# Halved and regrouped part loads, shared expert's weights first, one weighing moved to VectorE

**Profile.** The page is one execution under the profiler, slowest core; times in us unless marked ns, Lnnn a source line. Parts: engine busy times, 40 slices in busy tenths (PEclk is TensorE's granted clock), DMA queues, the critical chain, the costliest instruction groups (busy, mean ns, idle before and its releaser), DMA issues. The chain is left out here.

```text
span 1626.0 us, 21744 instructions
## 1 busy us (share of the span) xinstructions
PE 1395.3 (86%) x7738; PEld 784.8 (48%) x7738; DVE 996.2 (61%) x1942; ACT 639.7 (39%) x1366; POOL 409.7 (25%) x424
## 2 busy tenths in 40 slices
PE   4388989799679959895899999998999888979998
PEld 2123333566423345563466666668344345653443
DVE  5478876552458956235798999863344566544444
ACT  3544545332134334221576777651422203214221
POOL 1233334155210004541434343410400001114000
PEclk9589999699889979897899999997999988959999
DMA  4301100501233232103111111102000020020000
GB/s 107 82 22 41 33 10 2 233 14 34 79 92 110 58 142 92 34 28 110 34 27 29 32 27 27 30 13 68 1 1 0 7 68 1 1 68 0 7 6 13
DMA packets 42118, 72.48 MB, mean 45 GB/s; under 512 B 10717, under 2 KB 23614, under 8 KB 40470
## 3 DMA queue, kind: packets, MB, share of 16 engines
q1 hardware_dynamic: 39330, 65.96, 13.3%
q0 software_dynamic: 2688, 5.21, 1.1%
HBM read 48.57 MB, written 14.29 MB: 39 GB/s over the span
## 5 line engine op out<-in xcount | busy, mean ns | idle before, releaser
L1888 ACT ACTIVATE prob<-sc,nmax 128x512 f32<-128x512 f32 (+3 forms) x256 | 131.6, 526 | 12.4 <-DVE nmax L1937 11.9
L1949 DVE TENSOR_SCALAR prob<-prob,inv 128x512 f32<-128x512 f32 (+3 forms) x256 | 127.4, 550 | 3.4
L2337 ACT ACTIVATE pt<-st 128x512 f32<-128x512 f32 (+1 forms) x192 | 90.2, 522 | 99.0 <-PE st L2248 73.1
L465 DVE TENSOR_TENSOR su<-sg,pu 128x512 f32<-128x512 f32 x78 | 53.6, 687 | 115.5 <-ACT sg L404 115.5
L1937 DVE TENSOR_REDUCE nmax<-sc 128x2 f32<-128x1024 f32 (+3 forms) x128 | 102.4, 820 | 33.7 <-PE sc L1839 32.9
L1898 ACT ACTIVATE probT<-tp 128x1024 f32<-128x1024 f32 (+1 forms) x96 | 84.7, 882 | 86.3 <-PE tp L1849 86.3
L340 PE MATMUL po<-hid,Wd 128*128 128x512 f32 x208 | 110.5, 613 | 7.6 <-DVE hid L469 7.6
L329 PE MATMUL pa<-xnT,Wg 128*128 (+1 forms) x208 | 108.4, 603 | 4.8 <-ACT su L392 4.1
L404 ACT ACTIVATE sg<-pa 128x512 f32<-128x512 f32 x78 | 46.6, 597 | 164.2 <-PE pg L333 164.2
L330 PE MATMUL pu<-xnT,Wu 128*128 (+1 forms) x208 | 107.6, 599 | 0.0
L693 ACT ACTIVATE sg<-pa 128x366 f32<-128x366 f32 (+1 forms) x88 | 45.8, 520 | 141.3 <-PE pu L617 141.3
(11 more groups left out here) (347 smaller groups left out, 2829.1 us busy)
## 6 DMA issues: line engine op xcount, KB each, us to landing
vb<-v_rows SPq DMA_DIRECT2D x32, 256.0 KB, 5.1
shifted<-plain SPq DMA_DIRECT2D x128, 64.0 KB
Wg<-in_ff_wg SPq DMA_DIRECT2D x2, 2048.0 KB
Wu<-in_ff_wu SPq DMA_DIRECT2D x2, 2048.0 KB
Wd<-in_ff_wd SPq DMA_DIRECT2D x2, 2048.0 KB
outbox<-zeros SPq DMA_DIRECT2D x8, 512.0 KB, 5.6
back<-outbox SPq DMA_DIRECT2D x8, 512.0 KB, 5.8
rows_in<-xn SPq DMA_DIRECT2D x8, 256.0 KB, 4.3
```

The lines of the kernel that those rows point to most:

```text
L1888: ins = nc.scalar.activation(prob[:, s % 3, e, at:at + w], sc[:, s % 2, e, at:at + w], ACT.Exp, bias=nmax[:, s % 3, e, i:i + 1], accum_out ...
L1949: ins = nc.vector.tensor_scalar(p, p, inv[:, s % 3, e, i:i + 1], None, ALU.mult)
L2337: nc.scalar.activation(pt[:, p % 2, e, u * T:u * T + w], st[:, n % 3, 0:w], ACT.Exp).then_inc(expd.sem, 1)
```

**Timings so far.**

| | before |
|---|---|
| median of the runs | 1633.0 us |
| profiled execution, its own time | 1627.83 us |
| its span in the trace | 1626.0 us |
| busy PE / DVE / ACT / POOL | 86% / 61% / 39% / 25% |
| first layer's pipeline of pairs | from 55.53 us to 284 us |
| second layer's norm, weights' loads issued | from 294.16 us |

**Reference program.**

```python
def _L0_attn_a_ref(x, w_attn, w_proj, decay_raw):      # B, T, H, D = 4, 512, 16, 8
    q, k, v = jnp.split(x @ w_attn, 3, axis=-1)        # each then (B, H, T, D)
    causal = jnp.where(idx[None, :] > idx[:, None], NEG_INF, 0.0)
    decay = jax.nn.softplus(decay_raw)
    logw = -jnp.log1p(decay[:, None, None] * jnp.log1p(dist))   # dist = max(i - j, 0)
    scores = einsum('bhqd,bhkd->bhqk', q, k) / sqrt(D) + causal[None] + logw
    y = einsum('bhqk,bhkd->bhqd', softmax(scores), v)
    return y @ w_proj

def _L0_ffn_ref(...):                                  # 7 routed experts, top 2, d_ff 512
    h = _layernorm(x, ln_g, ln_b)
    ...                                                # top 2, slots by a running count, capacity 366
    ye = einsum('ecf,efd->ecd', silu(a) * b, W2)       # routed
    shared = silu(h @ W1s) * (h @ W3s) @ W2s           # every token
    return routed + shared
```

**Patch.** It has six parts. (1) The first batch's parts are loaded in two halves of four pairs, each with its own semaphore, and the stores of batches 2 and 3 come after the maxima of groups 2 and 3 instead of right behind that load. (2) Later batches' parts are loaded behind the maxima of two groups (runs 0 and 1, then run 2) instead of three. (3) Key tile 3 is weighed on VectorE, behind tile 1, and its two mask products on TensorE go; GpSimd keeps tile 2. (4) The softplus sum that the tables need comes after the third batch's cut instead of the fourth's. (5) In the expert layers the shared expert's weights are loaded first, with a semaphore of their own. (6) `ident` is loaded right behind the first quarter of x, and nothing waits for it in the opening.

```diff
-def load_parts(sp, S, b, run, qs, ks, parts_q, parts_k):
+def load_parts(sp, done, b, run, qs, ks, parts_q, parts_k, lo=0, hi=A_PAIRS):
...
+        sp.dma_start(qs[rows, b % 2, lo:hi, :].rearrange("p h t -> p (h t)"),
+                     parts_q[b, e, 0:many, :, lo * T:hi * T].rearrange("c d n -> (c d) n")).then_inc(done.sem, 16)
+        sp.dma_start(ks[rows, b % 2, lo:hi, :].rearrange("p h t -> p (h t)"),
+                     parts_k[b, e, run, :, lo * T:hi * T].unsqueeze(0).broadcast_to([many, A_HD, (hi - lo) * T])).then_inc(done.sem, 16)
...
             sp.wait_ge(cut_stored[0].sem, cut_stored[0].at(PER_STORE))
-            for run in range(len(RUNS)):
-                load_parts(sp, S, 0, run, qs, ks, parts_q, parts_k)
-            send_parts(2)
-            send_parts(3)
-
-            for half in cut_stored:
-                sp.wait_ge(half.sem, half.at(PER_STORE * (B // 2)))
+            for done, lo in ((ahead_half, 0), (loaded[0], A_PAIRS // 2)):
+                for run in range(len(RUNS)):
+                    load_parts(sp, done, 0, run, qs, ks, parts_q, parts_k, lo, lo + A_PAIRS // 2)
             for g in range(GROUPS):
                 send_maxima(g)
-                for nb in range(1, B):
-                    run = g - GPB * (nb - 1)
-                    if run == 0 and nb >= 2:
+                if g in (2, 3):
+                    send_parts(g)
+                nb, step = g // GPB + 1, g % GPB
+                if nb < B and step < 2:
+                    if step == 0:
+
+                        sp.wait_ge(cut_stored[nb % 2].sem, cut_stored[nb % 2].at(PER_STORE * (nb // 2 + 1)))
+                    if step == 0 and nb >= 2:
 
                         sp.wait_ge(crossed.sem, crossed.at(6 * A_PAIRS * (nb - 1)))
-                    if 0 <= run < len(RUNS):
-                        load_parts(sp, S, nb, run, qs, ks, parts_q, parts_k)
+                    for run in ((0, 1), (2,))[step]:
+                        load_parts(sp, loaded[nb % 2], nb, run, qs, ks, parts_q, parts_k)
...
                 if u == 1:
                     for e in range(2):
-                        piece(e, 3, T - P, False, False)
-                    for e in range(2):
-                        mask(e, T - P).then_inc(crossed.sem, 1)
+                        piece(e, 3, T - P, False, True).then_inc(crossed.sem, 1)
...
             def weigh(p):                                   # GpSimd
                 h = 2 * (p % A_PAIRS)
-                for kj, unit in ((3, 1), (2, 2)):
-
-                    pool.wait_ge(expd.sem, expd.at(6 * p + 2 * unit + 2))
-                    column, wd = KEY_AT[kj], T - kj * P
-                    q = pt[:, p % 2, :, column:column + wd]
-                    nc.gpsimd.tensor_tensor(q, q, weight[:, h:h + 2, 0:wd], ALU.mult).then_inc(weighed2.sem, 1)
+                pool.wait_ge(expd.sem, expd.at(6 * p + 6))
+                q = pt[:, p % 2, :, KEY_AT[2]:KEY_AT[2] + 2 * P]
+                nc.gpsimd.tensor_tensor(q, q, weight[:, h:h + 2, 0:2 * P], ALU.mult).then_inc(weighed2.sem, 1)
...
-            dve.wait_ge(expd0.sem, expd0.at(3))
-            nc.vector.tensor_tensor(softplus[:, :], softplus[:, :], dt[:, :], ALU.add).then_inc(expd0.sem, 1)
+                if b == 2:
+                    dve.wait_ge(expd0.sem, expd0.at(3))
+                    nc.vector.tensor_tensor(softplus[:, :], softplus[:, :], dt[:, :], ALU.add).then_inc(expd0.sem, 1)
...
                 if 0 <= p + 1 < PAIRS:
                     weigh(p + 1, 1)                         # VectorE
+                    weigh(p + 1, 3)
                 if ahead(p):
                     largest(p + AHEAD, 2)
...
         def load(sp):                                       # ffn0
...
-            for dst, src in ((Wg, D["ff0_wg"]), (Wu, D["ff0_wu"])):
-                sp.dma_start(dst[:, :], src).then_inc(big.sem, 16)
-            sp.dma_start(Wd[:, :, :], D["ff0_wd"]).then_inc(big.sem, 16)
+            for done, cols in ((first, slice(E * FF0_DIM, F)), (big, slice(0, E * FF0_DIM))):
+                tiles = slice(cols.start // P, cols.stop // P)
+                for dst, src in ((Wg, D["ff0_wg"]), (Wu, D["ff0_wu"])):
+                    sp.dma_start(dst[:, cols], src[:, cols]).then_inc(done.sem, 16)
+                sp.dma_start(Wd[:, tiles, :], D["ff0_wd"][:, tiles, :]).then_inc(done.sem, 16)
...
-            pe.wait_ge(loaded, loaded_at)                   # capacity_block
+            pe.wait_ge(*shared_here)
             for j, (kind, i) in enumerate(jobs):
                 if kind == "expert" and i == 0:
+                    pe.wait_ge(*all_here)
...
                         sp.dma_start(X[:, b * TPB:(b + 1) * TPB, :], xt[:, b * TPB:(b + 1) * TPB, :]).then_inc(came[b].sem, 16)
-                    sp.dma_start(ident[:, :], D["ident"]).then_inc(start, 16)
-                    sp.wait_ge(start, 16)
+                        if b == 0:
+                            sp.dma_start(ident[:, :], D["ident"]).then_inc(came[b].sem, 16)
```

More of the change, by code:

```diff
@@ L130, in _ @@
                     if came is not None:
-                        dve.wait_ge(came[b].sem, came[b].at(16))
+                        dve.wait_ge(came[b].sem, came[b].at(32 if b == 0 else 16))
                     for t in range(TPB):
@@ L485, in routed_experts, with capacity_block @@
         s.passed(B)
-def capacity_block(nc, S, X, xn, xnT, lp, Wg, Wu, Wd, gb, rows_in, outbox, ident, C, loaded, loaded_at, clear_outbox, outbox_zeroed):
+def capacity_block(nc, S, X, xn, xnT, lp, Wg, Wu, Wd, gb, rows_in, outbox, ident, C, shared_here, all_here, clear_outbox, outbox_zeroed):
     E, FT, CAP = FF0_EXPERTS, FF0_DIM // P, FF0_CAPACITY
@@ L2051 @@
 KEY_AT = (0, T, 2 * T, 2 * T - P)
-def load_parts(sp, S, b, run, qs, ks, parts_q, parts_k):
-    loaded = S["loaded0"], S["loaded1"]
+def load_parts(sp, done, b, run, qs, ks, parts_q, parts_k, lo=0, hi=A_PAIRS):
     first, many = RUNS[run]
@@ L2097, in decay_heads @@
                            "weighed", "a_weighed2", "a_valued", "a_normed", "a_oturned", "a_onormed"))
-        loaded = S["loaded0"], S["loaded1"]
+        loaded, ahead_half = (S["loaded0"], S["loaded1"]), S["big"]
         logs, tables, kept = S["chosen"], S["counted"], S["parted"]
@@ L2195, in scores @@
                 if u == 0:
-                    if p % A_PAIRS == 0:
+                    if p == 0:
+                        pe.wait_ge(ahead_half.sem, ahead_half.at(PER_LOAD))
+                    elif p == A_PAIRS // 2:
+                        pe.wait_ge(loaded[0].sem, loaded[0].at(PER_LOAD))
+                    elif p % A_PAIRS == 0:
                         pe.wait_ge(loaded[batch(p) % 2].sem, loaded[batch(p) % 2].at(PER_LOAD * (batch(p) // 2 + 1)))
@@ L2269, in values @@
                 if kj == 0:
-                    pe.wait_ge(weighed.sem, weighed.at(2 * p + 1))
+                    pe.wait_ge(weighed.sem, weighed.at(3 * p + 1))
                     if p % 2 == 0 and p >= 2:
@@ L2273, in values @@
                 if kj == 1:
-                    pe.wait_ge(weighed.sem, weighed.at(2 * p + 2))
+                    pe.wait_ge(weighed.sem, weighed.at(3 * p + 2))
                 if kj == 3:
-                    pe.wait_ge(weighed2.sem, weighed2.at(2 * p + 1))
+                    pe.wait_ge(weighed.sem, weighed.at(3 * p + 3))
                 if kj == 2:
-                    pe.wait_ge(weighed2.sem, weighed2.at(2 * p + 2))
+                    pe.wait_ge(weighed2.sem, weighed2.at(p + 1))
                 for e in range(2):
@@ L2459, in weigh @@
                 h = 2 * (p % A_PAIRS)
-                dve.wait_ge(expd.sem, expd.at(6 * p + 2 * kj + 2))
+                dve.wait_ge(expd.sem, expd.at(6 * p + 2 * min(kj, 1) + 2))
                 column, wd = KEY_AT[kj], T - kj * P
@@ L2496, in decay_heads @@
         half.passed(PER_LOAD * (B // 2))
+    ahead_half.passed(PER_LOAD)
     for s, n in ((expd0, 4), (scored, 3 * PAIRS), (maxed, 3 * PAIRS), (cut_ready, GROUPS), (turned, GROUPS), (rows_copied, GROUPS),
-                 (rows_sent, PER_SEND * GROUPS), (crossed, 6 * PAIRS), (expd, 6 * PAIRS), (weighed, 2 * PAIRS), (weighed2, 2 * PAIRS),
+                 (rows_sent, PER_SEND * GROUPS), (crossed, 6 * PAIRS), (expd, 6 * PAIRS), (weighed, 3 * PAIRS), (weighed2, PAIRS),
                  (valued, PAIRS), (o_copied, GROUPS), (o_turned, GROUPS), (normed, GROUPS), (logs, A_HEADS), (tables, A_HEADS // 4),
@@ L2539, in attention_decay @@
             big.passed(9 * 16)
-            for c in came:
-                c.passed(16)
+            for b, c in enumerate(came):
+                c.passed(32 if b == 0 else 16)
             decay_heads(nc, S, xnT, w, drow, softplus, V, qs, ks, parts_q, parts_k, log_dist, keep, weight, Y, C, ident)
@@ L2553, in ffn0 @@
         xn, xnT = room.sb("xn", [P, NT, P]), room.sb("xnT", [P, B * T])
-        small, big = S["small"], S["big"]
+        small, big, first = S["small"], S["big"], S["made"]
         def load(sp):
@@ L2566, in ffn0 @@
         small.passed(32)
```

(11 more changed lines are left out.)

**Forecast.** The prediction saw TensorE waiting for parts and weights, and in every other pair a loop with VectorE. Terms -20 - 9 + 5 - 1 - 9 - 1.5 = -35.5 us, taken as -33, gave 1600 us, range 1590 to 1612.

**Effect.** The edit hardly moved the run time (+0.47%).

The kernel after took 1639.2 us in the median of seven runs (1638.49 to 1643.58), the kernel before 1633.0 us (1631.04 to 1635.89). The ratio is 1.0047, with a 95% interval of 1.0035 to 1.0058: slower by half a per cent, where 33 us less had been forecast.

The account below looks back on a forecast made before the run.

Parts of the forecast that it names:

- The weighing on VectorE: Pairs: a third weighing costs VectorE 0.32 us of 0.95, partly hidden; some 0.2 us a pair over 28 pairs, +5 us.
- The boundaries, -20 us: Three batch boundaries, 6.7 us each: the last run of parts, issued two pairs earlier, closes all three, -20 us.
- The start of the pairs, -9 us: First scores' 22.3 us wait: half the bytes gate them and two batches' stores no longer compete, -9 us.
- The expert layers, -9 us: TensorE waits 9.1 us for weights in two places; the shared eighth should land long before, -9 us.
- The opening, -1.5 us: The opening ends at 8.3 us on the transfer of ident; loading it earlier gives -1.5 us.
- The tail, -1 us: In the tail, the change to the weighing was to gain 1 us, -1.
- The prediction's way to the other side: Pairs: VectorE's full 0.32 us on 32 pairs, half clock, delayed maxima's rows; some 1645 us; slower had chance 0.02.

**Why the prediction was wrong.**

The main cause of the measured outcome is a collision of VectorE and GpSimd, made by the move of one weighing, and lying ahead of the result for which TensorE waits. With GpSimd's own weighing cut to 8 of 256 columns and nothing else changed, the kernel took 1615.8 us instead of 1639.2, 23.4 us less. With all work left as it is and only VectorE's small weighing placed behind that result, it took 1613.8 us, 25.4 us less. With the weighing undone it took 1611.8 us: so the other five parts of the change gain 21 us, and the collision costs more than that.

The prediction's terms add up to -35.5 us, and the kernel took 6.2 us more. Of these 42 us the weighing accounts for some 23, and the other five parts, which gained 21.2 us where their terms give 39.5, for 18.

- **The weighing on VectorE.** The prediction said "the cost is some 0.2 us a pair over 28 pairs, +5 us". That step failed. It was right for VectorE's own work: with GpSimd's weighing cut to 8 columns a pair takes 6.09 us instead of 5.84, and the kernel about 4 us more than with the weighing undone. But it priced the instruction as if VectorE were alone. GpSimd weighs its key tile at just that moment, and in every second pair VectorE's small weighing took 1.49 us instead of 0.41 and ended 0.3 us behind GpSimd's. As it stood ahead of the last maximum, for which TensorE's next scores wait, the loop of the two engines grew by 1.07 us. Behind the gap of 1.77 us on TensorE its granted clock was 0.53 for 1.85 us, near its lower level of 1.2 GHz, and the pair there, in which VectorE was not held, took 7.14 us as well.
- The row of VectorE alone, which carried the sum, could not show this. GpSimd's rows in the trace of before could have (start and duration first):

```profile
77.96 1.94 POOL L2413 TENSOR_TENSOR pt<-pt,weight 128x256 f32<-128x256 f32 x2
79.06 1.93 DVE L2463 SCALAR_TENSOR_TENSOR pt<-pt,weight 128x1024 f32<-128x1024 f32 x1
...
183.78 0.95 DVE L2463 SCALAR_TENSOR_TENSOR pt<-pt,weight 128x768 f32<-128x768 f32 x1
184.62 1.27 POOL L2413 TENSOR_TENSOR pt<-pt,weight 128x512 f32<-128x512 f32 x1 [0.92 <-ACT pt L2337]
```

GpSimd's 512-column weighing began at 184.62 us, when VectorE's 768-column one was just ending, and lasted until 185.89. In the undisturbed pairs of before the two kept clear of each other with nothing to spare. By these rows a further weighing right behind VectorE's, from 184.73 us, would be held for some 1.1 us (an estimate). The first two rows look like such a hold already: VectorE's 1024-column weighing, 1.22 us long elsewhere, took 1.93 us where it began while GpSimd was weighing until 79.90 us.

- The Trainium skill, "SBUF — State Buffer", section "Who interferes with whom", states that a VectorE instruction with two inputs in SBUF contends with a GpSimd instruction that reads SBUF, that the ports which they share are an exclusive lock, and that on this chip `tensor_reduce` never contends. This case agrees: VectorE's weighing ended 0.3 us after GpSimd's, GpSimd's took 1.53 and 2.04 us where it met VectorE's against 1.26 us alone, and the maximum that ran beside the latter kept its 0.68 us.
- **The boundaries, -20 us.** The prediction said that "all three boundaries should close", as the last parts would be issued two pairs earlier. This failed too. With the weighing undone, the way from the fifth pair's maxima to the last pair's took 177.3 us instead of 178.2: 0.9 us gained of 20. Only the first boundary closed (by the starts of the maxima it cost 1.2 us instead of 6.1); the second and third cost 8.4 and 8.0 us instead of 6.9 and 5.7. The parts did come in time, but there the rows of maxima, six small transfers whose issue takes 4 us, came behind eight loads of parts, and TensorE waited 6.7 and 6.4 us for them. With half the bytes in the loads of these two batches the kernel took 1594.2 us instead of 1611.8; with the loads spread over three groups again, 1616.7 us. The prediction looked at when the loads are issued, and not at the rows that were then issued behind them.
- **The start of the pairs, -9 us.** Right: the first scores begin at 46.96 us instead of 55.53, and the fourth pair's maxima 8.5 us earlier; the tables kept up, as GpSimd's last step on them began at 64.43 us instead of 72.94. Whether the halved loads or the postponed stores brought this was not tested.
- **The expert layers, -9 us.** Right in mechanism and size with the weighing undone: 4.3 and 3.8 us less. In the kernel after they are 1.9 and 3.5 us. The second layer had gained 5.6 us up to the shared expert's first product with its down weights, and lost most of it after the dispatch: TensorE waited 3.1 us for the first rows, and its next 6.4 us ran at a granted clock of 0.50, where before it waited 1.1 us and ran at 1.00. Which way this falls differs from run to run of these kernels, and what decides it was not tested.
- **The opening, -1.5 us.** Wrong: VectorE starts at 8.31 us against 8.30. The prediction had the opening end with the transfer of `ident`, but the row that it cites names TensorE's sequencer (PEq) as what VectorE waited for. In both kernels VectorE, ScalarE and TensorE raise 47 semaphores each in the opening; TensorE's sequencer is last with 7.9 us, the two others are through by 5.0 us. `ident` had landed at 7.4 us before and at 3.9 us after, and the end did not move. VectorE's first instruction still waits for `ident` in the kernel after, together with the first quarter of x, but both were there long before.
- **The tail, -1 us.** Not borne out: from the last maxima to the next norm it takes 39.4 us instead of 38.1. It takes 36.9 and 38.1 us in two kernels that both weigh key tile 3 on GpSimd, and from 36.6 to 39.4 us with the weighing on VectorE, so a gain or loss of 1 us cannot be read there.
- In sum: without the weighing, -39.5 us by the prediction's terms, measured -21.2 us; the weighing, +4 with its tail, measured +27.4 us. The prediction's way to the other side had the three ingredients, a longer loop, half the clock and late rows, but gave a slower kernel a chance of 0.02. It took the longer loop at VectorE's own 0.32 us on 32 pairs, and had no collision in it.

**What to carry to other kernels.**

When an elementwise operation with two inputs in SBUF is moved from GpSimd to VectorE, lay GpSimd's remaining rows beside the new place: here the overlap cost 23 us and the instruction 4, and the overlap falls on whatever stands behind in VectorE's order. Put such an operation behind the result that another engine waits for; here that alone was worth 25 us. When loads are issued earlier, look for the small urgent transfers that now stand behind them: 6.7 us of wait came from bytes, not from the number of transfers. And read the releaser in a row before blaming a transfer: the row of the opening named TensorE's sequencer, and a transfer that landed 3.5 us earlier gained nothing.

**What the runs showed of the hardware.**

- A two-input elementwise instruction on VectorE and one on GpSimd held each other up until the other had ended: 0.41 us became 1.49 us on VectorE, 1.26 us became up to 2.04 us on GpSimd. A maximum over PSUM on VectorE ran unharmed beside GpSimd's (0.68 us).
- Behind a gap of 1.77 us on TensorE (one in every second pair) its granted clock fell from 1.00 to 0.53, and four products took 1.85 us instead of 1.05. With GpSimd's weighing cut to 8 columns TensorE's waits for the same maximum were at most 1.1 us (15.3 us in 27 waits), and its granted clock was 1.00 from 146.5 to 183 us. From 110 to 280 us, boundaries included, it was 0.96 there, against 0.85 in the kernel after.
- Small transfers came late beside large ones from the same queue: six rows issued from 124.20 us on were there only at 136.7 us, with loads ahead of them issued until 121.6 us. With half the bytes in the loads the wait for them was gone.
- Raising 47 semaphores took TensorE's sequencer 7.1 us (0.8 to 7.9 us), VectorE's and ScalarE's 4.2 and 3.1 us (0.8 to 5.0 and 0.7 to 3.8 us, kernel before).
